# A message-passing layer: edge steps written out with gathers 12 steps ahead, and node groups with the second feed-forward product in float32

**Trace summary.** The page is one execution under the profiler, slowest core; times in us unless marked ns, Lnnn a source line. Parts: engine busy times, 40 slices in busy tenths (PEclk is TensorE's granted clock), DMA queues, the critical chain, the costliest instruction groups (busy, mean ns, idle before and its releaser), DMA issues.

```text
span 1385.0 us, 26209 instructions
## 1 busy us (share of the span) xinstructions
PE 1103.2 (80%) x5566; PEld 860.5 (62%) x5566; DVE 1130.1 (82%) x5051; ACT 909.4 (66%) x1941; POOL 1151.3 (83%) x1217
## 2 busy tenths in 40 slices
PE   1724645445421999999999999999999999999998
PEld 1724635445421677777777777777777777777776
DVE  4825646555422999999999999999999999999993
ACT  1312212222111888888888888888888888888885
POOL 4437877777765899999999999999999999999996
PEclk9766675756655999999999999999999999999999
DMA  8994343343232122222222222222222222222221
GB/s 300 352 325 88 67 82 67 68 84 68 25 27 38 51 88 91 68 91 90 69 91 89 70 91 88 71 91 88 71 91 87 72 91 87 72 91 85 74 84 39
DMA packets 86715, 130.23 MB, mean 94 GB/s; under 512 B 21054, under 2 KB 34759, under 8 KB 86680
## 3 DMA queue, kind: packets, MB, share of 16 engines
q1 hardware_dynamic: 65816, 117.01, 25.2%
q0 software_dynamic: 20864, 12.85, 6.9%
HBM read 71.47 MB, written 58.30 MB: 94 GB/s over the span
## 4 chain that ended last, share of the span: by engine, by line
DVE 45%; issue 26%; POOL 13%; DMA 9%; PE 4%; SPq 1%; ACT 1%; DVEq 1%; POOLq 0%; ACTq 0%
POOL aggregate_table L394 8%; DVE raw L763 6%; DVE z L820 5%; DMA aggregate_table<-fill_rows 5%; DVE w L794 5%; DVE raw L787 5%; POOL xs L380 5%; DVE raw L738 4%; DVE y L722 4%; DVE x L733 3%; DVE mv L751 3%; DMA aggregate_table<-sums,where_i 2%; DVE mv L776 2%; DVE mv L801 2%; DVE var L781 1%
## 5 line engine op out<-in xcount | busy, mean ns | idle before, releaser
L507 ACT ACTIVATE hT<-ps_h,bf_all 128x512 f32<-128x512 f32 x392 | 270.9, 692 | 7.3 <-PE ps_h L884 1.1
L417 POOL TENSOR_TENSOR hT_lo<-hT,hT_hi 128x512 fp32r<-128x512 f32 x196 | 246.7, 1279 | 3.3 <-ACT hT_hi L512 3.3
L449 POOL TENSOR_SCALAR xn<-x,r,nb 128x128 f32<-128x128 f32 x392 | 206.3, 538 | 19.8 <-POOL nb L443 19.8
L394 POOL DMA_INDIRECT aggregate_table<-sums,where_i x100 | 163.7, 1637 | 54.2 <-issue 30.1
L899 PE MATMUL ps_y<-hT,wf 128*128 128x512 f32 x392 | 200.4, 593 | 1.3 <-ACT hT L507 1.3
L434 POOL TENSOR_TENSOR r<-var,neg_half 128x8 f32<-128x8 f32 x98 | 162.7, 1660 | 18.2 <-DVE var L757 9.0
L884 PE MATMUL ps_h<-xT_hi,wf_hi 128*128 128x512 f32 x392 | 171.8, 438 | 0.6 <-DVE xT_lo L746 0.6
L884 PE MATMUL ps_h<-xT_hi,wf_lo 128*128 128x512 f32 x392 | 154.8, 395 | 0.0
L884 PE MATMUL ps_h<-xT_lo,wf_hi 128*128 128x512 f32 x392 | 154.4, 394 | 0.0
L820 DVE SCALAR_TENSOR_TENSOR z<-w,r,tab 128x128 f32<-128x128 f32 x392 | 120.8, 366 | 37.4 <-DMA tab<-aggregate_table 37.2
L380 POOL DMA_INDIRECT xs<-x_dram,src_i x100 | 100.8, 1008 | 49.8 <-issue 29.2
(11 more groups left out here) (110 smaller groups left out, 2974.4 us busy)
## 6 DMA issues: line engine op xcount, KB each, us to landing
aggregate_table<-fill_rows SPq DMA_DIRECT2D x25, 1024.0 KB, 6.1
xn<-x_dram SPq DMA_DIRECT2D x98, 256.0 KB, 2.8
tab<-aggregate_table SPq DMA_DIRECT2D x98, 256.0 KB, 2.7
out_dram<-y SPq DMA_DIRECT2D x98, 256.0 KB, 2.1
dst_row_i<-dst_dram SPq DMA_DIRECT2D x24, 256.0 KB, 3.8
attr<-edge_attr_dram SPq DMA_DIRECT2D x24, 256.0 KB, 4.0
xs<-x_dram,src_i POOLq DMA_INDIRECT x100, 2.7
aggregate_table<-sums,where_i POOLq DMA_INDIRECT x100, 3.4
```

The lines of the kernel that those rows point to most:

```text
L394: nc.gpsimd.indirect_dma_start(table, bass.IndirectOffsetOnAxis(where_i[k][0:parts, j:j + 1], 0), sums[k][0:parts, j, :], None, compute_op ...
L417: nc.gpsimd.tensor_tensor(hT_lo[:, c, :], hT[:, c, :], hT_hi[:, c, :].bitcast(f32), ALU.subtract).then_inc(n_gelu_lo, 1)
L449: last_xn2 = nc.gpsimd.tensor_scalar(xn2[g.slot(2)][:, j, :], x2[g.slot(2)][:, j, :], r3[:, j:j + 1], nb3[:, j:j + 1], ALU.mult, ALU.add)
L507: nc.scalar.activation(hT[:, c, :], ps_h[c % 3][:, :], ACT.Gelu, bias=bf1_all[:, c:c + 1]).then_inc(n_gelu, 1)
```

**Starting point.**

- time, median of 3 (lowest to highest): 1386.73 us (1386.53 to 1390.11)
- span of the profiled execution: 1385.0 us (no other time of its own is listed)
- TensorE products, busy: 1103.2 us, 80%
- VectorE busy: 1130.1 us, 82%
- ScalarE busy: 909.4 us, 66%
- GpSimd busy: 1151.3 us, 83%
- first load of the finished table by the node groups: 436.85 us
- DMA traffic, first 104 us: 300 to 352 GB/s
- granted TensorE clock, 60 to 300 us; 900 to 1000 us: 0.66; 1.00

**Reference program.**

```python
def _layernorm(x, axis=-1, eps=1e-05):
    return (x - mean(x)) / sqrt(var(x) + eps)

def _L0_gnn_ref(x, edge_index, edge_attr, g1, b1, g2, b2, eps_gin, Wg1, bg1, Wg2, bg2, Wf1, bf1, Wf2, bf2):
    xn = layernorm(x, g1, b1)
    msg = relu(xn[src] + edge_attr)
    aggr = segment_sum(msg, dst, num_segments=N)
    h = (1.0 + eps_gin) * xn + aggr
    h = relu(h @ Wg1 + bg1) @ Wg2 + bg2
    x = x + h
    xn2 = layernorm(x, g2, b2)
    f = gelu(xn2 @ Wf1 + bf1, approximate=False) @ Wf2 + bf2
    return x + f

h = maximum(_layernorm(x), 0.0)
return x + _L0_gnn_ref(h, edge_index, edge_attr, ...)
# x: 50000 x 128; src, dst: 12500 (dst sorted); edge_attr: 12500 x 128; Wf1: 128 x 512; Wf2: 512 x 128; all float32
```

**Modification.** The edge steps are written out in place of a hardware loop. All source and destination indices are loaded at once, ahead of the steps; GpSimd issues the gathers of 12 steps and then, in turn, a step's scatters and the gathers of the step 12 later. The rings grow: 8 slots for gathered rows, 12 for sums. The power of the edge steps is replaced by ScalarE's square root, VectorE's reciprocal and one Newton step on VectorE. The filling of the table has four transfers in flight instead of two. In the node groups the gelu's output stays in float32 for all four chunks and is the stationary operand, so that the second product comes out in rows: its high and low parts (a second gelu, a subtraction on GpSimd), the transposes back and ScalarE's eviction go. The bias of that product is added on GpSimd to the skip sum. The normalization of z moves in part to ScalarE (scale and bias in one activation), and VectorE does one product and one addition of 128x512 in place of two passes of four instructions. Waits, buffers and the order of VectorE's pieces change accordingly.

```diff
-    SPLIT = 2
-    DOWN_ORDER = (*range(SPLIT, HC), *range(SPLIT))
...
+        LEAD = 12
+        ER, GR, SR = 4, 8, 12
+        FR = 4
...
+            for t in range(-2, STEPS):
+                period(*(t + k if 0 <= t + k < STEPS else None for k in (2, 1, 0)))
...
+            def load_indices():
+                whole = (STEPS - 1) * ROWS
+                for vector, there in ((src, src_i), (dst, dst_i)):
+                    sp.dma_start(there[:, 0:STEPS - 1, :], vector[0:whole].rearrange("(s p j) -> p s j", p=P, j=TILES)).then_inc(index_in, 16)
+                    sp.dma_start(there[0:LAST_P, STEPS - 1, :], vector[whole:EDGES].rearrange("(p j) -> p j", j=TILES)).then_inc(index_in, 16)
...
-                if part >= 2:
-                    sp.wait_ge(table_filled[part % 2], 16 * (part // 2))
+                if part >= FR:
+                    sp.wait_ge(table_filled[part % FR], 16 * (part // FR))
...
-            fill_after = {1: (0, 2), 2: (2, 4), 3: (4, 7), 4: (7, 11), 5: (11, 18), 6: (18, FILL_PARTS)}
...
+            load_indices()
+            load_edges(0)
+            load_edges(1)
+            part = 0
+            for s in range(2, STEPS):
+                load_edges(s)
+                while part < min(FILL_PARTS, 3 * (s - 1)):
+                    fill_table(part)
+                    part += 1
+                if s == 9:
+                    load_weights()
...
+                k, parts = s % GR, parts_of(s)
+                if s == 0:
+                    pool.wait_ge(index_in, 16 * 4)
+                if s >= GR:
+                    pool.wait_ge(es_raw, s - GR + 1)
+                    pool.wait_ge(es_u, s - GR + 1)
...
+                if s == 0:
+                    for r in range(FR):
+                        pool.wait_ge(table_filled[r], 16 * len(range(r, FILL_PARTS, FR)))
...
-                    pool.wait_ge(es_arg, stat.done())
-                    if stat.low >= 1:
-                        pool.wait_ge(es_pre, stat.done(back=1))
-                    nc.gpsimd.tensor_tensor(e_r[0:parts, :], e_arg[0:parts, :], neg_half[0:parts, 0:TILES], ALU.pow).then_inc(es_r, 1)
...
+            for s in range(LEAD):
+                gather_x(s)
+            for s in range(STEPS):
+                scatter_sums(s)
+                if s + LEAD < STEPS:
+                    gather_x(s + LEAD)
...
+                    nc.gpsimd.tensor_tensor(skip[:, :, :], xn[g.slot(XR)][:, :, :], x2[g.slot(2)][:, :, :], ALU.add).then_inc(n_skip, 1)
+                    pool.wait_ge(n_skip, g.done())
                     if g.low >= XR:
                         pool.wait_ge(n_y, g.done(back=XR))
-                    nc.gpsimd.tensor_tensor(res[g.slot(XR)][:, :, :], xn[g.slot(XR)][:, :, :], x2[g.slot(2)][:, :, :], ALU.add).then_inc(n_res, 1)
+                    nc.gpsimd.tensor_tensor(res[g.slot(XR)][:, :, :], skip[:, :, :], bf2_tiles[:, :, :], ALU.add).then_inc(n_res, 1)
...
-                    for c in range(SPLIT):
-                        low_part(mlp, c)
...
+                    act.wait_ge(es_arg, s + 1)
+                    if s >= 1:
+                        act.wait_ge(es_guess, s)
+                    nc.scalar.activation(e_root[0:parts, :], e_arg[0:parts, :], ACT.Sqrt).then_inc(es_root, 1)
...
-            def mlp_out(g):
-
-                act.wait_ge(n_used, g.done(HC))
-                if g.low >= 1:
-                    act.wait_ge(n_psy, g.done(back=1))
-                nc.scalar.activation(yT[:, :], ps_y[:, :], ACT.Identity, bias=bf2_col[:, 0:1]).then_inc(n_yT, 1)
...
                 nc.scalar.activation(hT[:, c, :], ps_h[c % 3][:, :], ACT.Gelu, bias=bf1_all[:, c:c + 1]).then_inc(n_gelu, 1)
-                if c < SPLIT:
-
-                    if g.low >= 1:
-                        act.wait_ge(n_used, g.done(HC, back=1) - (HC - 1 - DOWN_ORDER.index(c)))
-                    nc.scalar.activation(hT_hi[:, c, :], ps_h[c % 3][:, :], ACT.Gelu, bias=bf1_all[:, c:c + 1]).then_inc(n_gelu_hi, 1)
...
+                    act.wait_ge(n_nb2, g.done())
+                    if g.low >= 1:
+                        act.wait_ge(n_scaled, g.done(back=1))
+                    for j in range(TILES):
+                        last_t = nc.scalar.activation(t[:, j, :], u[k][:, j, :], ACT.Identity, bias=nb2[:, j:j + 1], scale=r12[k][:, TILES + j:TILES + j + 1])
...
+                    dve.wait_ge(es_root, s + 1)
+                    nc.vector.reciprocal(e_guess[0:parts, :], e_root[0:parts, :]).then_inc(es_guess, 1)
...
+                    dve.wait_ge(es_guess, s + 1)
+                    nc.vector.scalar_tensor_tensor(out=e_half[0:parts, :], in0=e_arg[0:parts, :], scalar=-0.5, in1=e_guess[0:parts, :],
+                                                   op0=ALU.mult, op1=ALU.mult).then_inc(es_half, 1)
...
+                        if i == 0:
+                            dve.wait_ge(es_half, s + 1)
+                            nc.vector.tensor_tensor(e_off[0:parts, :], e_half[0:parts, :], e_guess[0:parts, :], ALU.mult).then_inc(es_off, 1)
+                        if i == 1:
+                            dve.wait_ge(es_off, s + 1)
+                            nc.vector.scalar_tensor_tensor(out=e_r[0:parts, :], in0=e_off[0:parts, :], scalar=1.5, in1=e_guess[0:parts, :],
+                                                           op0=ALU.add, op1=ALU.mult).then_inc(es_r, 1)
...
+                if mlp and mlp.low >= 1:
+                    finish(mlp.after(-1))
...
+                    dve.wait_ge(n_r12, g.done())
+                    if g.low >= 1:
+                        dve.wait_ge(n_t, g.done(back=1))
+                    nc.vector.scalar_tensor_tensor(out=nb2[:, :], in0=mv2[:, :, 0], scalar=-1.0, in1=r12[k][:, TILES:2 * TILES],
+                                                   op0=ALU.mult, op1=ALU.mult).then_inc(n_nb2, 1)
...
-                    dve.wait_ge(n_r12, g.done())
-                    dve.wait_ge(n_w, g.done())
-                    dve.wait_ge(tab_in[k], g.done_in_slot(2))
+                    dve.wait_ge(n_t, g.done())
                     if g.low >= 2:
                         dve.wait_ge(n_psz, g.done(back=2))
-                    for j in range(TILES):
-                        last_z = nc.vector.scalar_tensor_tensor(out=z[k][:, j, :], in0=w[:, j, :], scalar=r12[k][:, TILES + j:TILES + j + 1],
-                                                                in1=tab[k][:, j, :], op0=ALU.mult, op1=ALU.add)
-                    last_z.then_inc(n_z, 1)
...
+                    g1_by_tile = g1_eps[:, :].rearrange("p (j f) -> p j f", j=TILES)
+                    nc.vector.tensor_tensor(z[k][:, :, :], t[:, :, :], g1_by_tile, ALU.mult).then_inc(n_scaled, 1)
+                    dve.wait_ge(n_scaled, g.done())
+                    dve.wait_ge(tab_in[k], g.done_in_slot(2))
+                    nc.vector.tensor_tensor(z[k][:, :, :], z[k][:, :, :], tab[k][:, :, :], ALU.add).then_inc(n_z, 1)
...
-                if c < SPLIT:
-                    pe.wait_ge(n_gelu_lo, g.done(SPLIT) - (SPLIT - 1 - c))
-                    nc.tensor.matmul(ps_y[:, :], wf2_hi[:, c, :], hT_hi[:, c, :], start=first, stop=False)
-                    nc.tensor.matmul(ps_y[:, :], wf2_lo[:, c, :], hT_hi[:, c, :], start=False, stop=False)
-                    nc.tensor.matmul(ps_y[:, :], wf2_hi[:, c, :], hT_lo[:, c, :], start=False, stop=last).then_inc(n_used, 1)
-                else:
-                    pe.wait_ge(n_gelu, g.done(HC) - (HC - 1 - c))
-                    nc.tensor.matmul(ps_y[:, :], wf2[:, c, :], hT[:, c, :], start=first, stop=last).then_inc(n_used, 1)
...
+                if c == 0 and g.low >= 1:
                     pe.wait_ge(n_y, g.done(back=1))
-                transposes(ps_zy, yT).then_inc(n_psy, 1)
+                pe.wait_ge(n_gelu, g.done(HC) - (HC - 1 - c))
+                for j in range(TILES):
+                    last_y = nc.tensor.matmul(ps_y[:, j * P:(j + 1) * P], hT[:, c, j * P:(j + 1) * P], wf2[:, c, :],
+                                              start=(c == 0 and j == 0), stop=(c == HC - 1 and j == TILES - 1))
+                last_y.then_inc(n_used, 1)
```

More of the change, by code:

```diff
@@ L116, in gnn_layer @@
         wf2 = sb("wf2", [P, HC, P])
[L117 to L123, removed]
+        LEAD = 12
+        ER, GR, SR = 4, 8, 12
+        FR = 4
+        src_i = sb("src_i", [P, STEPS, TILES], i32)
+        dst_i = sb("dst_i", [P, STEPS, TILES], i32)
+        dst_f = sb("dst_f", [P, STEPS, TILES])
         dst_row_i = [sb(f"dst_row_i{k}", [P, ROWS], i32) for k in range(ER)]
         attr = [sb(f"attr{k}", [P, TILES, P]) for k in range(ER)]
-        xs = [sb(f"xs{k}", [P, TILES, P]) for k in range(2)]
+        xs = [sb(f"xs{k}", [P, TILES, P]) for k in range(GR)]
         us = sb("us", [P, TILES, P])
@@ L138, in gnn_layer @@
         e_arg = sb("e_arg", [P, TILES])
+        e_root = sb("e_root", [P, TILES])
+        e_guess = sb("e_guess", [P, TILES])
+        e_half = sb("e_half", [P, TILES])
+        e_off = sb("e_off", [P, TILES])
```

(139 more changed lines are left out.)

251 lines of the change are left out of this document (94 added, 157 removed).

**Effect.** New time over old: 1.0159, so slower.

| | before | after |
|---|---|---|
| time, median (lowest to highest) | 1387.51 us (1386.53 to 1390.11) | 1409.41 us (1409.05 to 1410.24) |
| ratio to before | | 1.0159 (95% interval 1.0145 to 1.0174) |
| span of the profiled execution | 1385.0 us | 1407.3 us |
| first load of the finished table | 436.9 us | 409.8 us |
| from there to the end | 948.1 us | 997.5 us |

The two parts of the change went opposite ways: the edges ended 27.1 us earlier, the node groups took 49.4 us longer, and 49.4 - 27.1 is the 22.3 us by which the spans differ.

What follows compares the result with a forecast made beforehand. GpSimd was taken to bound the edges until about 440 us, then full TensorE and VectorE the node groups, with 9.2 us a group after. 1387 - 48 (edges) - 20 (groups) = 1319 us; predicted 1320 us, range 1285 to 1354.

Steps and rivals of the forecast that it cites:

- The edge stage gives 48 us: Edge steps, GpSimd-bound: 13 x 12.35 + 12 x 10 = 281 us, first table load near 387 us, about -48 us.
- The check by the kernel before: Edge steps before: 19 x 14.3 + 6 x 10 from 97 us give the 437 us seen.
- TensorE loses 0.2 to 0.3 us a group: Node groups: products (1.4 us) and transposes (0.4 us) go, two float32 chunks cost about 0.81 us each.
- A loop opens through x2, GpSimd, the power, ScalarE's copy and VectorE, 9.2 us: Node groups: loop estimated at 9.2 us, taken as the time a group; 98 x 0.2 = -20 us.
- the way to the other side: Node groups: GpSimd's second addition and four-engine loop give 10.0 us a group, +57 against -48 us, 1396 us; slower 0.04.
- VectorE loses some 1.5 us: Node groups, 9.4 us each with VectorE full before: its work falls by some 1.5 us.

**Why the prediction was wrong.**

The forecast was 1320 us (1285 to 1354), faster; the kernel took 1409.41 us, 1.6% slower. The main cause is ScalarE's scaled copy t, the first part of the normalization that yields z. The change put it on ScalarE behind aT (the relu between the two products of the first layer) and a gelu. It closes a loop through TensorE, ScalarE and VectorE of 10.0 us a group, where the group had taken 9.46 us. With t alone put back on VectorE the kernel took 1341.13 us, 68 us less than with the change as made and 3.4% less than before. That t acts through a loop, and not as mere work, is shown by two cuts: the same 0.66 us of TensorE's work a group gave nothing where it lay outside the loop (1409.87 us) and 30 us inside it (1379.01 us; one run each).

- **"The edge stage gives 48 us": right in kind, too large.** It gave 27 us in the changed kernel (first table load at 409.8 instead of 436.9 us), and 34.5 us in a kernel with the new edges and the old node groups (first table load at 402.4 us, time 1352.1 us, 0.976 of before). Three terms were mis-sized. The filling of the table was taken to end near 100 us as before; the first scatter came at 110.5 us, and the queue of SyncE shows the last of the 25 filling transfers issued at 103.01 us, behind ten loads of weights and one more step's edges, against 89.7 us before, where the weights came after the fillings. A step with gathers took 13.15 us and not 12.35 us. The forecast had read it from the first step alone, 14.06 us, where the 18 steps that carried gathers before took 14.55 us on average ((358.84 - 96.94) / 18), and it left out the 0.30 us that GpSimd stands idle before the next scatter also without a power. The last step took 20.3 us until the table was loaded, not 16; 4.7 us of it are a pause of GpSimd between two scatters, whose cause stays open. (The check by the kernel before, 19 steps of 14.3 us and 6 of 10 us from 97 us on, gives 429 us, or 435 us with the landing, not the 437 us that are seen; its trace has 18 steps with gathers and 7 without.) Together, with about 2 us for the steps without gathers and the last: 10.5 + 13 x 0.8 + 2 = 23 us, the difference between the predicted 387 us and the measured 409.8 us.
- **"TensorE loses 0.2 to 0.3 us a group": met, in part by luck.** A float32 chunk of the second product (128 of its 512 hidden features) was sized too low. A chunk in eight instructions of 128x128 takes 0.86 to 0.89 us between starts (24 instructions from 940.57 us to 943.16 us for three chunks), not 0.81. But where TensorE is the limit, with t on VectorE, a group takes 9.26 us against 9.46 us before: 0.2 us less. Only 0.05 us of that is busy time (98.5% of 9.46 us before, all of 9.26 us after); the rest is idle time of TensorE that the forecast did not count. "FP8 and Floating Point Precision" of the Trainium skill, in its notes on TensorE's precision, says that true float32 takes four passes through the array. The trace agrees roughly: 0.86 us for such a chunk is 3.7 times the 0.23 us of one float32r product of the same 512 columns.
- **"A loop opens through x2, GpSimd, the power, ScalarE's copy and VectorE, 9.2 us": this is the step that failed.** That a loop would open was seen, but the wrong one was added up, as if t started when its bias was ready. In the trace t's last input, the bias nb2 that hangs on GpSimd's power, is ready at 945.92 us, and t starts at 946.71 us. With GpSimd's power 0.64 us shorter the changed kernel took 1400.13 us, 9 us less, where the loop of the forecast would have given 63 us. ScalarE takes its instructions in order, and ahead of t stand aT, which waits for three products of TensorE, and a gelu. TensorE does those three only behind three chunks of the second feed-forward product and six products of the first, and these come behind the transposes of z. So z waits for t, t for aT, aT for TensorE, and TensorE for the z of the group before: 0.5 + 2.6 + 1.5 + 0.7 us on TensorE, 1.2 us to the start of t, 1.65 us for t, 1.7 us for two VectorE passes and some 0.2 us of hand-over make 10.0 us. "PSUM — Partial Sum Buffer" of the Trainium skill (Engine vs sequencer instructions) calls ScalarE's queue strict FIFO; the trace agrees: t starts only when the gelu ahead of it is nearly through, 0.8 us after its own input.
- **"GpSimd's second addition and a loop over four engines make the group 10.0 us, 1396 us in all", the way to the other side: right in kind, with the wrong parts in it.** The group did take 10.0 us, 49 us in all and not 57, and the edges gave 27 us and not 48; that makes 1409 us. The second addition lies off the path: GpSimd stood idle 0.4 us on average for the variance right behind it. The 10.0 us were met partly by luck, as the loop that ran was another. The way was given a chance of only 0.04 because the loop was judged shorter than TensorE's work.
- **"VectorE loses some 1.5 us": it did, and more.** It went from 98.9 to 75.8 us in 100, which is 9.35 to 7.56 us a group. Freeing it bought nothing here, as the work went to another engine in the middle of a loop.

TensorE's total work is not the cause: with 0.66 us of it taken out of each group behind aT the time stayed at 1409.87 us, and with the same amount taken out between the transposes of z and aT it fell to 1379.01 us. That the second cut gave 30 us and not 65, and that t moved ahead of the gelu gave 2.7 us and not 44, points to further loops that are nearly as long. One goes through GpSimd's two powers and xn2 (the output of the last layer norm, which GpSimd makes) to the transposes of xn2, and is shown by a pair of runs: with t ahead of the gelu, 0.64 us off the power gave 26 us (1406.74 to 1380.29 us), while with t in its place the same cut gave only 9 us. With both edits a group takes 9.7 us, and the chain of waits then runs through ScalarE's t, gelus and u, xT_hi and VectorE's statistics; this third loop was read from the chain of waits and not tested by a run of its own. Nor was t tried on ScalarE ahead of aT. In the edges, the first scatter is late because the last filling is: it came 7.5 us behind that filling's issue, before 7.2 us. The 24th filling had been issued by 84.7 us; then came 14.5 us of weights and 3.8 us of edges. That moving the weights behind the fillings, as before, would win this time back was not tried.

**What to carry to other kernels.**

Moving work off a full engine can cost time where the new place stands, in its engine's order, behind something that waits for the work's own consumer. For each moved instruction, write down what is ahead of it in its engine's order and what that waits for, around until the loop closes, and compare the sum with the busiest engine's time for a period. When one loop is shortened, expect the next to stand close behind: here a group took 9.97 us, 9.96 us with t moved ahead of the gelu, 9.68 us with the power shortened too, above TensorE's own 9.26 us, so that single repairs gave 3 to 30 us and only taking t off ScalarE gave 68 us.

**What the runs showed of the hardware.**

- GpSimd's TENSOR_SCALAR on 128x128 in xn2 takes 0.447 us when VectorE is not in a tensor-tensor pass over z, and up to 0.997 us in the kernel in which such a pass from SBUF falls on it; VectorE's pass of 0.692 us takes up to 0.88 us where it overlaps xn2. The Trainium skill, "SBUF — State Buffer" (Who interferes with whom), says that a VectorE instruction with two SBUF inputs contends with a GpSimd instruction that reads SBUF. These rows agree. This lengthened the second loop just when the first was shortened.
- With four filling transfers in flight and gathers running ahead, one filling of 1 MB took 12.7 us to land (median), where with two in flight it had taken 6.1 us: twice as many in flight, each about twice as long. In the second fortieth of the span 407 GB/s were moved, against 352 GB/s before.
